# Two attention stages in loop turns of eight batches, and the causal cut of the bucketed one moved from a mask product to VectorE

## Chip, cores and metric

One core of a Trainium2 chip. The metric is the device time of the whole program in microseconds, as the median of several runs.

## What is computed

Input: 32 batches of 512 tokens of 256 channels, float32. Four parts run one after the other, each with a residual around a layer norm. In short:

```python
x = x + attn_a(_layernorm(x))   # bucketed attention of 16 heads, then a feed-forward part
x = x + ffn(_layernorm(x))      # router: top 2 of 8 experts, capacity, two products
x = x + attn_b(_layernorm(x))   # full attention of 16 heads with a linear position bias
x = x + ffn(_layernorm(x))

# in attn_a, per batch, buckets of 64 tokens, heads of 16 channels
kc = concat([previous bucket's k, own k]); vc = the same of v
scores = einsum('bnihd,bnjhd->bnhij', qb, kc) * scale
mask = (j < BUCKET) | (j - BUCKET <= i)
attn = softmax(where(mask, scores, -inf))
x = x + (attn @ vc) @ w_out + b_out
return x + gelu(_ln(x) @ w1 + b1) @ w2 + b2
```

So a query sees the 64 keys of the bucket before its own, and those of its own that aren't behind it.

## The kernel before, in words

Four phases follow one another: `phase_local` (attn_a with the first router), `phase_experts`, `phase_alibi` (attn_b with the second router), `phase_experts` again. The change is in `periods`, which both attention phases use, and in `phase_local`.

**Periods.** A period is one step of a software pipeline over batches: stage A (attention) of batch i, S (row maxima, values) of batch i + 1, F (norm, transposes, projections q and k) of batch i + 2, O (output product and feed-forward part) of batch i - 1, C (norm and router) of batch i - 2. Every engine runs its own copy of the same list, and the engines meet by semaphores. `periods` (L340) writes out periods -2 to 1, runs 13 turns of a loop over two periods (2 to 27), and writes out the rest.

**Units.** A period of the local phase has 49 units u. In units 0 to 39 stand the 40 score steps of the batch: 4 groups of four heads, 5 key tiles, 2 pairs of heads. A slot is two steps (one key tile of one group). Key tile 0 has 128 queries a head, tiles 1 to 3 have 192, tile 4 has 64 keys and 64 queries. `MISC` (L406) is a list written by hand of what else TensorE does in which unit, in banks 5 to 7; units 40 to 48 hold the feed-forward part (`f1`, `f2`), whose first product uses the bank of the transposed maxima (`mT`, 0) of unit 39.

**A score step** (`scores`, L844) is two products into one bank: the identity times a bfloat16 mask of 0 and -1e30, then keys times queries from stacks of 97 rows (six 16-row parts and the row of maxima). ScalarE takes the exponential into `pr` (two buffers). `products` (L857) multiplies `pr` with the values, one slot at a time, one unit after the slot's second step.

**Row maxima** (`maxima`, L872, on VectorE L743): 32 jobs a batch, each two products and two reductions against `mask_q`; the negated maxima go into the query stack as a row. VectorE takes all its work in program order: in unit 12 it waits for y (L788), which SyncE loads after the 12 transfers of `stack_half` (L533) and to which GpSimd adds a bias (L614); in units 27 to 29 it has the router's rank chain (L235 to L251).

```python
M.matmul(to, identb[0:nk, 0:nk], mask_k[0:nk, m0:m0 + nq]...broadcast_to([nk, 2, nq]),
         start=True, stop=False)
M.matmul(to, KS[p][0:STACK + 1, hp, kt * P:kt * P + nk], QS[p][0:STACK + 1, 2 * hp:2 * hp + 2, q0:q1],
         start=False, stop=True).then_inc(full[e], 1)
```

## Time and profile before

| | |
|---|---|
| median of 3 runs | 6507.45 us (6507.35 to 6511.43) |
| the profiled execution | 6514.27 us, of which the trace spans 6512.5 |
| local phase | from 0 to about 2900 us |
| second attention phase | from about 3500 to about 6000 us |
| TensorE, VectorE, ScalarE, GpSimd busy | 90%, 57%, 43%, 28% of the span |

Busy shares are means over pieces with different limits. The ends of matrix products are modelled, and they overlap, so the starts of neighbouring products tell more than their durations. "issue" behind an idle time means that the trace shows nothing that the engine waited for.

### The profile page before, as it was taken

Reading aid. Unit: us, or ns where it says so; the run is one execution under the profiler, and the core shown is the slowest. Engines: PE = TensorE matmul, PEld = TensorE weight load, DVE = VectorE, ACT = ScalarE, POOL = GpSimd, SP = SyncE. Lnnn points to the kernel's source line nnn. Section 1 sums busy time; section 2 is a strip of 40 time slices with the busy share of each in tenths; the row PEclk is TensorE's granted clock in tenths of the full one; section 3 lists DMA queues with packets and bytes.
Section 4 is the critical chain, followed back from the end, with each engine's and each line's share of the span. In section 5 each row is a group of like instructions: output and inputs, shape, how many; then the busy total and the mean of one; then the engine's idle time right before and its main releaser. Section 6 shows DMA issues by size and latency. Waiting matters only on the chain. (4 is left out here: it accounts for less than half of the span.)

```text
span 6512.5 us, 116208 instructions
## 1 busy us (share of the span) xinstructions
PE 5891.5 (90%) x34564; PEld 3575.1 (55%) x34564; DVE 3737.2 (57%) x12379; ACT 2817.2 (43%) x5409; POOL 1791.0 (28%) x1622
## 2 busy tenths in 40 slices
PE   4999999999999999987976999999999999999699
PEld 2566666666666666656962344444444444443598
DVE  4455555555555555534434777666767677675354
ACT  1333344433334343332322555555555555555233
POOL 1122222222222222123541222222222222222354
PEclk7899999999999999998987989899989899998799
DMA  8554455545444454304664555555554444442255
GB/s 206 109 102 104 105 107 112 106 102 100 95 91 91 96 99 96 68 20 117 152 115 88 101 100 100 99 101 102 102 100 92 87 85 85 85 85 49 66 109 90
DMA packets 480359, 638.09 MB, mean 98 GB/s; under 512 B 59939, under 2 KB 301881, under 8 KB 479772
## 3 DMA queue, kind: packets, MB, share of 16 engines
q1 hardware_dynamic: 417024, 561.31, 42.6%
q0 software_dynamic: 61760, 68.44, 6.1%
q8 instruction: 339, 5.55, 0.4%
q14 instruction: 212, 1.74, 0.1%
q10 hardware_dynamic: 1024, 1.05, 0.1%
HBM read 342.11 MB, written 320.34 MB: 102 GB/s over the span
## 5 line engine op out<-in xcount | busy, mean ns | idle before, releaser
L1542 DVE TENSOR_REDUCE b_nm<-b_bank 128x1 f32<-128x512 f32 x2048 | 1300.6, 684 | 592.9 <-PE b_bank L1690 586.9
L1465 ACT ACTIVATE b_pr<-b_bank 128x512 f32<-128x512 f32 x2048 | 1115.9, 598 | 570.8 <-PE b_bank L1681 461.7
L743 DVE CUSTOM_DVE_ANT_0 l_bank<-l_bank,l_mask_q 128x192 f32<-128x192 f32 x2048 | 681.8, 386 | 809.1 <-PE l_bank L879 738.4
L1681 PE MATMUL b_bank<-b_QS,b_KS 53*128 53x512 f32 x2048 | 867.7, 507 | 130.4 <-ACT b_pr L1465 99.2
L1690 PE MATMUL b_bank<-b_KS,b_QS 52*128 52x512 f32 x2048 | 885.8, 499 | 99.3 <-DVE b_nm L1542 74.7
L651 ACT ACTIVATE l_pr<-l_bank 128x384 f32<-128x384 f32 (+2 forms) x1280 | 530.5, 424 | 639.1 <-PE l_bank L854 629.5
L1681 PEld LDWEIGHTS b_bank<-b_QS,b_KS 53*128 53x128 f32 x2048 | 346.4, 202 | 704.7 <-issue 359.9
L1617 PE MATMUL b_bank<-b_pr,b_VP 128*32 128x512 f32 x4096 | 629.5, 691 | 0.3
L854 PE MATMUL l_bank<-l_QS,l_KS 97*128 97x384 f32 (+2 forms) x1280 | 525.4, 417 | 0.0
L956 PE MATMUL l_bank<-l_nT,l_w 128*128 128x512 f32 x1024 | 494.6, 606 | 28.8 <-ACT l_mT L639 22.2
L639 ACT ACTIVATE l_parts<-l_bank,l_bf 128x512 f32<-128x512 f32 x256 | 175.9, 687 | 703.9 <-PE l_bank L956 703.9
L889 PE MATMUL l_bank<-l_w,l_parts 128*128 128x256 f32 x2048 | 479.1, 379 | 0.0
L889 PEld LDWEIGHTS l_bank<-l_w,l_parts 128*128 128x128 f32 x2048 | 389.7, 190 | 149.0 <-issue 107.6
L1690 PEld LDWEIGHTS b_bank<-b_KS,b_QS 52*128 52x128 f32 x2048 | 363.7, 199 | 192.0 <-DVE b_nm L1542 156.0
L879 PE MATMUL l_bank<-l_KS,l_QS 96*128 96x192 f32 x2048 | 425.1, 310 | 45.2 <-DVE l_nm L743 22.9
L852 PE MATMUL l_bank<-l_mask_k,l_identb 128*128 128x384 bf16 (+2 forms) x1280 | 389.4, 304 | 57.0 <-ACT l_pr L651 22.0
L287 POOL DMA_INDIRECT d_queue<-b_z,b_idx x256 | 253.2, 989 | 558.4 <-DVE b_idx L251 484.5
L879 PEld LDWEIGHTS l_bank<-l_KS,l_QS 96*128 96x128 f32 x2048 | 324.1, 197 | 145.7 <-issue 80.6
L1246 PE MATMUL e__bank<-e_w2p,e_h 128*128 128x256 f32 x3072 | 384.4, 285 | 0.7 <-DVE e_h L1188 0.7
L1232 PE MATMUL e__bank<-e_xT,e_w1p 128*128 128x512 f32 x1536 | 365.4, 394 | 11.7 <-DVE e_xT L1177 11.7
L1246 PEld LDWEIGHTS e__bank<-e_w2p,e_h 128*128 128x128 f32 x3072 | 372.7, 192 | 1.2 <-DVE e_h L1188 1.1
L1232 PEld LDWEIGHTS e__bank<-e_xT,e_w1p 128*128 128x128 f32 x1536 | 287.8, 190 | 70.0 <-issue 12.5
(229 smaller groups left out, 8939.4 us busy)
## 6 DMA issues: line engine op xcount, KB each, us to landing
l_QS<-d_q_parts SPq DMA_DIRECT2D x384, 128.0 KB, 7.3
l_KS<-d_k_parts SPq DMA_DIRECT2D x384, 128.0 KB, 7.8
b_QS<-d_q_parts SPq DMA_DIRECT2D x384, 128.0 KB, 6.7
b_KS<-d_k_parts SPq DMA_DIRECT2D x384, 128.0 KB, 7.2
e_x<-d_queue SPq DMA_DIRECT2D x64, 520.0 KB, 4.9
d_q_parts<-l_parts SPq DMA_DIRECT2D x64, 512.0 KB, 2.7
d_k_parts<-l_parts SPq DMA_DIRECT2D x64, 512.0 KB, 2.7
d_q_parts<-b_parts SPq DMA_DIRECT2D x64, 512.0 KB, 2.8
```

Of the source, the lines that this page charges most:

```text
L651: A.activation(pr[0:nk, slot % 2, 2 * e:2 * e + 2, 0:nq], bank[e][0:nk, 0:2 * nq].rearrange("p (h q) -> p h q", h=2), ACT.Exp).then_inc(fr ...
L743: ins = V.tensor_tensor_reduce(of_head, of_head, mask_q[:], 1.0, -3e38, ALU.add, ALU.max, nm[:, t, 2 * hp + e:2 * hp + e + 1])
L854: M.matmul(to, KS[p][0:STACK + 1, hp, kt * P:kt * P + nk], QS[p][0:STACK + 1, 2 * hp:2 * hp + 2, q0:q1], start=False, stop=True).then_inc( ...
L879: ins = M.matmul(bank[at][:, e * QW:(e + 1) * QW], QS[p][0:STACK, 2 * hp + e, t * P:(t + 1) * P], KS[p][0:STACK, hp, t * P:t * P + QW], st ...
L889: ins = M.matmul(bank[5 + q][:, t % 2 * C:(t % 2 + 1) * C], G[m % 4][:, t * P:(t + 1) * P], w2[:, m, :], start=m == 0 and t % 2 == 0, stop ...
L1232: ins = M.matmul(bank[k][:], w1[at][:, wp, c, m * P:(m + 1) * P], xT[:, xp, c, :], start=(c, wp, xp) == parts[0], stop=(c, wp, xp) == part ...
L1246: ins = M.matmul(bank[k][:, t % 2 * C:(t % 2 + 1) * C], h[:, hp, m, t * P:(t + 1) * P], w2[at][:, wp, m, :], start=(m, hp, wp) == parts[0] ...
L1465: A.activation(pr[:, slot % 2, 2 * (u % 2) + s, :], bank[k][:], ACT.Exp).then_inc(free[k], 1)
L1542: V.tensor_reduce(nm[:, k % TT, to:to + 1], bank[at][:], AX.X, ALU.max, negate=True).then_inc(free[at], 1)
L1617: ins = M.matmul(outputs[32 * s:32 * s + 32, :], VP[p][:, kt, HG * g + s, :], pr[:, slot % 2, s, :], start=kt == 0, stop=kt == TT - 1)
L1681: M.matmul(bank[k][:], of_parity(KS[p], s, ROWS + 1)[:, hp, kt * P:(kt + 1) * P], of_parity(QS[p], s, ROWS + 1)[:, hp, :], start=True, sto ...
L1690: M.matmul(bank[at][:], of_parity(QS[p], e, ROWS)[:, hp, t * P:(t + 1) * P], of_parity(KS[p], e, ROWS)[:, hp, :], start=True, stop=True).t ...
```

## The change

The loop over periods has turns of eight periods in both attention phases, three turns (periods 2 to 25), with two more periods written out behind it. In the local phase the mask product goes. In its place the stacks of keys and queries get four more rows: a key carries a 1 in the row of its bucket's number modulo 4, a query a 0 in the rows of the two buckets that it may see and -2^100 in the others. What is left, the causal half of the own bucket, is cut after the exponential: VectorE takes the smaller of `pr` and 3e38 and multiplies by a mask of 0 and 1, in place, once a slot and for four heads at a time (`cut_causal`). `pr` has three buffers, the products of a slot come two units later, and TensorE waits for the cut in place of the exponential.

```diff
-    with engine.Fori(1, NB // 2 - 2) as j:
-        for p in range(2):
-            period(2 * j + p, p, ALL_STAGES)
-    for i in range(NB - 4, NB + 2):
+    with engine.Fori(0, (NB - 8) // UNROLL) as j:
+        for q in range(UNROLL):
+            period(UNROLL * j + (2 + q), q % 2, ALL_STAGES)
+    for i in range(NB - 6, NB + 2):
         period(i, i % 2, stages(i))
...
-    pr, oT = sb("pr", [P, 2, HG, QW]), sb("oT", [P, NG, T])
+    pr, oT = sb("pr", [P, 3, HG, QW]), sb("oT", [P, NG, T])
...
-            pool.dma_start(KS[p][STACK:STACK + 1, :, :], a["c_one"]).then_inc(S["casts"], 16)
+            pool.dma_start(KS[p][STACK:ROWS, :, :], a["c_class_k"]).then_inc(S["casts"], 16)
+            pool.dma_start(QS[p][STACK + 1:ROWS, :, :], a["c_class_q"]).then_inc(S["casts"], 16)
...
-                        after(act, S["pv_done"], NG * NKT * i + slot - 1)
+                        after(act, S["pv_done"], NG * NKT * i + slot - 2)
...
-                if u in (11, 21, 31, 41) and "A" in on_now:
+                if u in (13, 23, 33, 43) and "A" in on_now:
...
+        def cut_causal(i, p, slot):
+
+            q0, q1, m0 = queries_of(slot % NKT)
+            nk, nq = min(P, KPAD - slot % NKT * P), min(q1 - q0, P - m0)
+            for e in range(2):
+                dve.wait_ge(free[e], JA.drained(i, ("st", 2 * slot + e)))
+                apart(dve, S["dve_passed"])
+            buf = (slot + 2 * p) % 3
+            V.scalar_tensor_tensor(pr[0:nk, buf, :, 0:nq], pr[0:nk, buf, :, 0:nq], 3e38,
+                                   causal[0:nk, m0:m0 + nq].unsqueeze(1).broadcast_to([nk, HG, nq]),
+                                   ALU.min, ALU.mult).then_inc(S["pr_masked"], 1)
+
         def period(i, p, on_now):
             n = i + 2
             for u in range(STEPS + FT + 1):
+                if "A" in on_now and u % 2 == 0 and 0 < u <= STEPS:
+                    cut_causal(i, p, u // 2 - 1)
...
-            M.matmul(to, identb[0:nk, 0:nk], mask_k[0:nk, m0:m0 + nq].unsqueeze(1).broadcast_to([nk, 2, nq]),
-                     start=True, stop=False)
-            M.matmul(to, KS[p][0:STACK + 1, hp, kt * P:kt * P + nk], QS[p][0:STACK + 1, 2 * hp:2 * hp + 2, q0:q1],
-                     start=False, stop=True).then_inc(full[e], 1)
+            M.matmul(to, KS[p][0:ROWS, hp, kt * P:kt * P + nk], QS[p][0:ROWS, 2 * hp:2 * hp + 2, q0:q1],
+                     start=True, stop=True).then_inc(full[e], 1)
...
-            for e in range(2):
-                pe.wait_ge(free[e], JA.drained(i, ("st", 2 * slot + e)))
+            pe.wait_ge(S["pr_masked"], NG * NKT * i + slot + 1)
...
-                if "A" in on_now and u % 2 == 1 and 0 < u // 2 <= NG * NKT:
-                    products(i, p, u // 2 - 1)
+                if "A" in on_now and u % 2 == 1 and 1 < u // 2 <= NG * NKT + 1:
+                    products(i, p, u // 2 - 2)
```

On VectorE, in the looped code of the local phase, units 25 to 28: the split of the last projection (`l_parts`), a job of row maxima (two reductions, each with its read of the accumulator), and the start of the rank chain. Before:

```order
L768 SCALAR_TENSOR_TENSOR l_parts<-l_bank,l_bqk,l_parts 128x512
L743 ISA l_bank,l_nm<-l_bank,l_mask_q 128x192
L743 ISA l_nm 128x1
...
L235 TENSOR_TENSOR l_rank<-l_bank,l_carry 128x32
L91 REGISTER_ALU
L237 TENSOR_TENSOR l_carry<-l_bank,l_carry 128x8
L238 TENSOR_TENSOR l_slot<-l_rank,l_base 128x32
L91 REGISTER_ALU
L242 TENSOR_TENSOR l_prod<-l_o,l_rank 128x32
```

Now:

```order
L788 SCALAR_TENSOR_TENSOR l_parts<-l_bank,l_bqk,l_parts 128x512
L741 REGISTER_ALU
L744 SCALAR_TENSOR_TENSOR l_pr<-l_pr,l_causal 128x4x128
L763 ISA l_bank,l_nm<-l_bank,l_mask_q 128x192
...
L235 TENSOR_TENSOR l_rank<-l_bank,l_carry 128x32
L91 REGISTER_ALU
L237 TENSOR_TENSOR l_carry<-l_bank,l_carry 128x8
L238 TENSOR_TENSOR l_slot<-l_rank,l_base 128x32
L91 REGISTER_ALU
L741 REGISTER_ALU
L744 SCALAR_TENSOR_TENSOR l_pr<-l_pr,l_causal 128x4x128
L242 TENSOR_TENSOR l_prod<-l_o,l_rank 128x32
```

A cut (L744) stands ahead of the maxima and another between two steps of the rank chain; whatever is behind one waits for it.

On TensorE, units 4 to 6 of the same code (`l_oT` are the transposes of the output of the batch before). Before:

```order
L852 MATMUL l_bank<-l_mask_k,l_identb 128x384
L854 MATMUL l_bank<-l_QS,l_KS 128x384
L974 REGISTER_ALU
L932 ISA
L934 MATMUL l_bank<-l_ident,l_oT 128x128 x4
L852 MATMUL l_bank<-l_mask_k,l_identb 128x384
L854 MATMUL l_bank<-l_QS,l_KS 128x384
L868 MATMUL l_bank<-l_pr,l_VP 32x192 x4
L877 REGISTER_ALU
L879 MATMUL l_bank<-l_KS,l_QS 128x192 x2
```

Now:

```order
L872 MATMUL l_bank<-l_QS,l_KS 128x384
L991 REGISTER_ALU
L949 ISA
L951 MATMUL l_bank<-l_ident,l_oT 128x128 x4
L872 MATMUL l_bank<-l_QS,l_KS 128x384
L881 ISA
L885 MATMUL l_bank<-l_pr,l_VP 32x128 x4
L894 REGISTER_ALU
L896 MATMUL l_bank<-l_KS,l_QS 128x192 x2
```

A score is one product, and the products with the values in unit 5 are those of slot 0 (128 queries), no longer those of slot 1 (192).

## Rows read from the trace of the kernel before

**Rows 1.** The page's first part: busy us, share of the span, instructions.

```profile
PE 5891.5 (90%) x34564; PEld 3575.1 (55%) x34564; DVE 3737.2 (57%) x12379; ACT 2817.2 (43%) x5409; POOL 1791.0 (28%) x1622
```

**Rows 2.** Stretches: length; busy PE, PEld, DVE, ACT, POOL; granted clock; DMA share; GB/s.

```profile
290.89:2545.02 2254.13, 2170.34 (x13990) 1448.47 (x13989) 1247.21 (x5878) 888.74 (x1793) 531.13 (x546) 0.99 0.49 100
2373.64:2545.02 171.38, 167.01 (x1077) 112.28 (x1078) 95.27 (x451) 67.17 (x137) 40.98 (x42) 0.99 0.48 94
...
2545.02:2723.81 178.79, 168.49 (x1077) 112.22 (x1076) 95.95 (x453) 68.39 (x138) 40.83 (x42) 0.98 0.47 87
3670.40:5740.88 2070.48, 1905.02 (x9938) 840.21 (x9934) 1449.87 (x3406) 1151.33 (x2158) 585.33 (x546) 0.91 0.50 96
...
5740.88:5894.73 153.85, 142.79 (x768) 61.53 (x764) 111.19 (x263) 88.15 (x166) 45.00 (x42) 0.93 0.48 87
```

**Rows 3.** Waits of TensorE from 465.5 to 2545 us: total, times, longest.

```profile
PE l_bank L852 <- issue: 18.9, 12, 1.9
...
PE l_bank L162 <- DVE l_y L788: 11.8, 12, 1.3
PE l_bank L920 <- issue: 8.0, 10, 1.2
```

**Rows 4.** Timeline of TensorE at a jump back in the second attention phase.

```profile
4307.32 0.79 PE L1681 MATMUL b_bank<-b_QS,b_KS 53*128 53x512 f32 x2 [3.56 <-issue]
```

**Rows 5.** Timeline of one local batch: from the end of the one before to y.

```profile
1418.21 0.69 DVE L802 TENSOR_TENSOR l_res<-l_bank,l_res 128x512 f32<-128x512 f32 x1 [0.25 <-PE l_bank L889]
...
1428.21 0.40 SPq L533 DMA_DIRECT2D l_y<-d_x  x1
...
1437.66 2.37 POOL L614 TENSOR_TENSOR l_y<-l_y,l_bo 128x1024 f32<-128x1024 f32 x1 [9.18 <-DMA l_y<-d_x]
...
1440.14 0.69 DVE L788 TENSOR_TENSOR l_y<-l_bank,l_y 128x512 f32<-128x512 f32 x1 [5.41 <-POOL l_y L614]
```

**Rows 6.** Timeline of TensorE: mask and score, then two products of maxima.

```profile
1508.64 0.33 PE L852 MATMUL l_bank<-l_mask_k,l_identb 128*128 128x384 bf16 x1
...
1508.98 0.37 PE L879 MATMUL l_bank<-l_KS,l_QS 96*128 96x192 f32 x2
1509.19 0.62 PE L920 MATMUL l_bank<-l_wqkv,l_hT 128*128 128x256 f32 x2
```

**Rows 7.** The line L1114: ns min/median/max on VectorE.

```profile
L1114 DVE TENSOR_TENSOR e_w2p<-e_w,e_w2p x16: 1219/1225/1225, 2981.6 to 6440.8; 128x1024 fp32r<-128x1024 f32 x16
```

**Rows 8.** A stretch of the same batch, columns as in rows 2.

```profile
1418.90:1434.80 15.90, 15.90 (x127) 11.93 (x126) 13.92 (x62) 6.95 (x16) 4.19 (x8) 1.00 0.99 137
```

**Rows 9.** Timeline of VectorE: the read that ends the last maxima of unit 37.

```profile
1470.02 0.14 DVE L743 DVE_READ_ACCUMULATOR2_ANT l_nm<- 128x1 f32 x1
```

**Rows 10.** Waits of VectorE from 1440.1 to 1470.2 us.

```profile
DVE l_bank L743 <- PE l_bank L879: 2.9, 3, 2.2
DVE l_parts L768 <- ACT l_parts L673: 2.4, 4, 1.2
DVE l_lg L187 <- PE l_bank L272: 1.2, 1, 1.2
```

**Rows 11.** Timeline of VectorE and GpSimd in one of the last batches.

```profile
2892.95 2.34 POOL L620 TENSOR_TENSOR l_res<-l_res,l_bf 128x1024 f32<-128x1024 f32 x1 [0.54 <-DMA l_res<-in_x]
2893.09 2.25 DVE L199 TENSOR_TENSOR l_eq<-l_eq,l_rev 128x32 f32<-128x32 f32 x1
```

**Rows 12.** Timeline of GpSimd in the batch from 1417.93 us.

```profile
1447.27 2.35 POOL L620 TENSOR_TENSOR l_res<-l_res,l_bf 128x1024 f32<-128x1024 f32 x1
1458.70 2.37 POOL L622 TENSOR_TENSOR l_res<-l_res,l_y 128x1024 f32<-128x1024 f32 x1 [9.07 <-DVE l_rows L154]
```

**Rows 13.** Stretches before and in a drop of the granted clock.

```profile
1554.80:1558.20 3.40, 2.67 (x26) 1.75 (x23) 1.50 (x9) 1.83 (x5) 0.00 (x0) 1.00 1.07 148
1558.20:1561.60 3.40, 3.40 (x4) 1.14 (x4) 0.61 (x4) 0.77 (x1) 0.17 (x1) 0.50 1.09 124
```

**Rows 14.** Timeline of TensorE in the first batch behind the local loop.

```profile
2565.47 1.44 PE L944 MATMUL l_bank<-l_wo,l_nT 128*128 128x256 f32 x3 [3.78 <-issue]
```

More of the change, by code:

```diff
@@ L381 @@
 HALF_DMAS = 12
+CLASSES = 4
 NKT, QW = 5, 3 * BUCKET
@@ L648, in period @@
                     if e == 0:
[L649 removed]
+                        after(act, S["pv_done"], NG * NKT * i + slot - 2)
                     act.wait_ge(full[e], JA.turn(i, ("st", u)))
[L651 removed]
+                    A.activation(pr[0:nk, buf, 2 * e:2 * e + 2, 0:nq],
                                  bank[e][0:nk, 0:2 * nq].rearrange("p (h q) -> p h q", h=2), ACT.Exp).then_inc(free[e], 1)
@@ L708, in _ @@
         dve.wait_ge(S["weights"], LOADED)
-        V.tensor_copy(identb[:], ident[:])
         V.tensor_copy(mask_q[:], masks[:, 0, :])
-        V.tensor_copy(mask_k[:], masks[:, 1, :])
+        V.tensor_copy(causal[:], masks[:, 1, 0:P])
         V.tensor_copy(w["tri"][:], trif)
@@ L868, in products @@
                 ins = M.matmul(outputs[32 * s:32 * s + 32, q0:q1], VP[p][0:nk, kt, HG * g + s, :],
-                               pr[0:nk, slot % 2, s, 0:nq], start=kt == 0, stop=kt == NKT - 1, skip_group_check=True)
+                               pr[0:nk, (slot + 2 * p) % 3, s, 0:nq], start=kt == 0, stop=kt == NKT - 1, skip_group_check=True)
             ins.then_inc(S["pv_done"], 1)
@@ L1757, in shape_constants @@
     qb, qi = b, j
-    mask_k = np.where((qb == kb + 1) | ((qb == kb) & (kj <= qi)), f(0), none)
-    c = {"c_ident": np.eye(P, dtype=f), "c_masks": np.stack([mask_q, mask_k], 1).astype(f)}
+    causal = ((qb == kb + 1) | ((qb == kb) & (kj <= qi))).astype(f)
+    c = {"c_ident": np.eye(P, dtype=f), "c_masks": np.stack([mask_q, causal], 1).astype(f)}
     c["c_tri"] = (q[:, None] <= q[None, :]).astype(f)
@@ L1766, in shape_constants @@
     c["c_spare"] = np.broadcast_to((NB * T + 1 + q[:, None]).astype(f), (P, TT)).copy()
-    c["c_one"] = np.ones((1, NPAIR, KPAD), f)
+    key_of, query_of = np.arange(KPAD) // BUCKET, np.arange(T) // BUCKET + 1
+    classes = np.arange(CLASSES)
+    own = key_of[None, :] % CLASSES == classes[:, None]
+    c["c_class_k"] = np.concatenate([np.ones((1, NPAIR, KPAD), f), np.broadcast_to(own[:, None, :], (CLASSES, NPAIR, KPAD)).astype(f)])
+    seen = (query_of[None, :] - classes[:, None]) % CLASSES <= 1
+    c["c_class_q"] = np.broadcast_to(np.where(seen, f(0), f(-2.0 ** 100))[:, None, :], (CLASSES, NH, T)).copy()
     def cut(v):
```

14 lines of the change are left out of this document (8 added, 6 removed).

## The prediction

> **What bounds the kernel now.** I read the page's first part [rows 1]: TensorE is the busiest engine at 90%. I call the local attention stage L and the second attention stage B. VectorE stands at 57% over the span, and the reader may take that for room; it isn't yet an answer, because it averages over pieces of a batch in which VectorE is idle. The table by stretches [rows 2] gives the prices: the 26 looped batches of L take 2254.1 us, those of B 2070.5 us. The last two looped batches of L have no jump between or behind them and take 171.4 us together, 85.7 each; the two unrolled ones of B take 153.9, 76.9 each.
>
> Then the waits of TensorE. At 12 jumps back in L it stands for 18.9 us before the first mask product, at 10 of them for another 8.0 us a moment later, both times for nothing that the trace shows [rows 3]. In B a jump shows as 3.56 us [rows 4].
>
> Last, one L batch from 1417.93 us, which has no jump at its start. Its beginning hangs on a transfer: VectorE closes the batch before at 1418.21 (0.69 us), SyncE issues its transfers in order and reaches that of y at 1428.21, GpSimd waits for it and adds the bias from 1437.66 for 2.37 us, and VectorE, idle for 5.41 us, goes on at 1440.14 [rows 5]. TensorE waits for that sum in 12 of 24 batches, 11.8 us in all [rows 3].
>
> **The jumps.** The loops have 13 turns of two batches, so 12 jumps; now 3 turns of eight, 2 jumps. Ten go in each stage. Price in L: 2254.1 less 26 x 85.7 = 25.9, over 12: 2.2 us. Price in B, against the mean 76.9 of the two unrolled batches: 2070.5 - 1999.9 = 70.6, over 12: 5.9 us. Gains: 22 us and 59 us. From below: only the idle time before the first product goes, 1.6 a jump in L and 3.6 in B, together 52 us. Above: an unrolled batch of B that is 1 us cheaper than this pair's mean would give 8.0 a jump, 80 us there. The order of work inside a batch isn't changed in B.
>
> **The mask product.** Forty go in each batch of L (24 of 384 columns, 8 of 256, 8 of 128). The 0.33 us of one is not what it costs, as it overlaps the score behind it. By starts: mask and score of 384 columns hold TensorE from 1508.64 to 1508.98, 0.34 us; two products of 192 columns in the same number format hold it from 1508.98 to 1509.19, 0.21 [rows 6]. So the mask costs 0.13, at least 0 and at most 0.34: 40 x 0.13 = 5.2 us of TensorE a batch. If TensorE were the bound throughout, 32 x 5.2 = 166 us would go. The 101 rows of the new stack in place of 97 cost no columns.
>
> **The cuts.** VectorE gets 20 new instructions a batch, one a slot: 12 of 512 elements, 8 of 256, both inputs in SBUF. Nearest row: 1024 elements, both inputs in SBUF, 1.225 us [rows 7]. Half and a quarter are 0.61 and 0.31. These are the low ends, since a start is paid each time; the high end is 0.69 for the long one, which the sum of y takes for 512 with one input in PSUM [rows 5]. I take 0.61 and 0.34, as a start mostly lies beside the instruction before. That is 10 us a batch. Whether it is hidden is decided by pieces.
>
> *To the sum of y.* VectorE works 13.9 of the 15.9 us up to 1434.8 and then waits [rows 8]. Cuts 0 to 5 add 3 us and end before 1440.1. The y transfer, issued by SyncE in the same order as before, doesn't come sooner; so this part neither gains nor loses, and what masks TensorE saves in it becomes a longer wait for y.
>
> *From the sum of y to the last row maxima that the feed-forward part needs* (1440.14 to 1470.16, 30.0 us [rows 5, 9]). The transposes of the maxima (unit 39) must be copied out of the bank that the first feed-forward product needs, so this is a hard end. Within it VectorE waits 2.9 us for products of maxima, 2.4 for ScalarE and 1.2 for the router's logits [rows 10]: 6.5 us, so its own work is 23.5. Cuts 6 to 17 lie in it, 8 x 0.61 + 4 x 0.34 = 6.2: 29.7 us, as much as the whole stretch now. **VectorE becomes the bound**, and the 5.2 us of masks become TensorE's waits. The order rows of the change show cuts ahead of maxima and in the middle of the rank chain.
>
> *The shared port.* In the last batches of L, where the phases shift, a router instruction of 32 elements, both inputs in SBUF, takes 2.25 us, three times the 0.69 of 512 elements [rows 5]: it begins when GpSimd has just begun one of its sums of 2.34 us, and ends with it [rows 11]. The Trainium skill ("SBUF — State Buffer", Who interferes with whom) states it as a rule: a VectorE instruction with two SBUF inputs and a GpSimd one that reads SBUF exclude one another for a whole instruction. The trace agrees, by the rows just named. Without such blocking the next 1.7 us would be 0 and the whole sum -73; I go by the rows. GpSimd's last sum starts 0.2 us after h2 is ready and takes 2.37 [rows 12]; one maxima job (0.6) and the split of a projection (0.7) lie between h2 and cut 12, so cut 12 waits 1.3. The sum at 1447.27 [rows 12] comes 1.6 us after the statistics; cut 8 just gets ahead of it, and the router's first comparison of two SBUF inputs then waits for its end, some 0.4 more than VectorE would have waited for the logits anyway. 29.7 + 1.7 = 31.4 against 30.0: 1.4 us a batch more. The last slot's products move from the attention part into the feed-forward part, where TensorE is full: 0.2. Sum 1.6 x 32 = 51 us slower.
>
> *The clock.* More idle time for TensorE can drop its clock. In the stretch from 1558.2 the granted clock is 0.50 (1.2 GHz), after a stretch in which TensorE was busy for 2.67 of 3.40 us, and 4 products start in it where 26 started in the one before [rows 13]. Such a stretch costs half its length, 1.7 us. None or each batch are the ends; I take one batch in five, 11 us, since waits of over a microsecond in L today are followed by it seldom (clock 0.99 over the loop [rows 2]).
>
> Other edits: two more loads at the start, once; ScalarE's exponentials wait for a slot freed one later of three buffers, so no longer; copies of outputs move two units with the products. I cost these at 0; uncovered, the loads would be about one landing, some 9 us as y's [rows 5], once.
>
> **Sum.** -22 - 59 + 51 + 11 = -19 us. On the profiled execution (6514.3, of which the trace spans 6512.5) that is 6495; it stands 7 us above the median of the runs, so against 6507.5 I forecast **6488**.
>
> **Rivals.**
> 1. *The clock decides, slower.* In the last third of the attention part TensorE would be idle about half the time while it waits for cuts, and the feed-forward part, where nothing covers it, would start at 1.2 GHz. Price 1.7 to 3.4 us in every batch: 54 to 109 us in place of 11. Time 6531, up to 6586. It decides from some 0.9 us a batch. For it: B, with shorter waits, has a clock of 0.91 [rows 2]. Against: L's products keep the clock through waits of 1.3 to 2 us at jumps. The Trainium skill ("TensorE: Matmul & The Clock Gate", HAM oscillation) says that waits before each tile's work can throttle the engine at each tile; by that, this rival would hold. Chance 0.27.
> 2. *VectorE has room.* No collision with GpSimd and cuts at the low end: 29.7 or less, nothing gained or lost on L's batches. 6507 - 22 - 59 - 10 = 6416. Against it stand rows 11. Chance 0.18.
> 3. *Masks are the gain.* TensorE stays the bound and the whole 5.2 us come back: 6507 - 81 - 166 = 6260. Needs y some microseconds sooner; chance 0.04.
> 4. *Longer code loses.* The two L batches behind the loop, run as straight code, take 178.8 us against 171.4 for the two before them, with one stop of 3.78 us for nothing shown [rows 2, 14]. If all 24 looped batches behaved so, 3.7 x 24 = 89 us come on top: 6577. The Trainium skill ("Runtime: NRT & Kernel Launch", Instruction fetch mechanics) speaks for long straight code, since fetch is sequential and a taken branch breaks it; the two L batches inside and behind a turn at 85.7 agree. Chance 0.06.
>
> **Numbers.** Forecast 0.45, with its own range 6450 to 6525. A measurement of this kernel can tell about 0.2%, 13 us, from no change. Of the forecast's 0.45 I give 0.27 to faster, 0.13 to the same, 0.05 to slower; rivals 2 and 3 are faster (0.22), rival 1 is 0.21 slower and 0.06 the same, rival 4 slower 0.04, else divided. Rounded: faster 0.50, same 0.20, slower 0.30. The range 6410 to 6560 holds the forecast, rival 2 and the lower half of rival 1; it leaves out under 2 in 10.
>
> **What the changed profile would show.** Two jumps left in each stage, with no idle time before the first score elsewhere; L batches of about 87.3 us, B batches near 77. VectorE in L without a wait between the sum of y and the last maxima, some cuts of over 1.5 us beside GpSimd's sums; TensorE waiting for cuts in units 27 to 37. L batches under 85 us would refute the bound on VectorE; half clock at the start of each feed-forward part would make rival 1 right; cuts all near 0.7 us would refute the collision.

## The result, and the profile after

The changed kernel takes 6681.32 us (median of 4 runs, 6678.56 to 6699.3) against 6507.4 us beside it: ratio 1.0264, 95% interval 1.0248 to 1.0281. The forecast was 6488, the range 6410 to 6560. It is slower by 174 us, and the profiled execution's span went from 6512.5 to 6676.8 us.

The page's first part, of the changed kernel (as [rows 1]):

```profile
PE 5929.7 (89%) x33284; PEld 3589.4 (54%) x33284; DVE 4078.4 (61%) x13018; ACT 2818.3 (42%) x5409; POOL 1845.6 (28%) x1624
```

TensorE makes 1280 products fewer and is busy for 38 us longer. That is the sign of a slower clock. The table by stretches, of the 26 batches that answer to those of [rows 2], in L and in B:

```profile
294.89:2714.43 2419.54, 2208.44 (x12951) 1464.54 (x12949) 1524.12 (x6398) 891.74 (x1793) 575.46 (x546) 0.90 0.48 93
3857.10:5909.26 2052.16, 1909.07 (x9936) 840.80 (x9933) 1451.49 (x3407) 1151.10 (x2158) 585.45 (x546) 0.91 0.51 96
```

L went from 86.7 to 93.1 us a batch and its clock from .99 to .90. Over the 26 batches that is 165 us, nearly the whole loss. B gained 18 us of the 59 forecast.

TensorE's waits from 480 to 2440 us (21 batches) of the changed kernel: total, times, longest. The rows of the jumps [rows 3] are gone, and the cuts stand first:

```profile
PE l_bank L885 <- DVE l_pr L744: 69.2, 73, 2.2
PE l_bank L162 <- DVE l_rows L801: 27.5, 21, 1.3
```

VectorE is not full before the sum of y. The timeline of the batch from 855.50 us, which answers to [rows 5]:

```profile
876.20 2.37 POOL L620 TENSOR_TENSOR l_y<-l_y,l_bo 128x1024 f32<-128x1024 f32 x1 [9.02 <-DMA l_y<-d_x]
...
878.69 0.69 DVE L808 TENSOR_TENSOR l_y<-l_bank,l_y 128x512 f32<-128x512 f32 x1 [4.27 <-POOL l_y L620]
```

Nor is it full behind it, where the prediction said that it would have no wait. These are the stretches from the sum of y to the last row maxima before the feed-forward part, columns as in [rows 2]: first of the batch of [rows 5] in the kernel before, then of the batch just shown in the changed one.

```profile
1440.14:1470.16 30.02, 28.08 (x228) 16.71 (x228) 21.64 (x99) 15.56 (x36) 9.62 (x8) 1.00 0.47 133
878.69:911.45 32.76, 28.09 (x204) 16.77 (x204) 28.51 (x112) 15.66 (x36) 9.43 (x7) 0.90 0.51 126
```

Over 25 middle batches, from the timelines, VectorE's own time in this stretch grew from 21.7 to 28.7 us, about what the cuts and the collision were forecast to add. The stretch grew from 30.9 to 35.1 us, and VectorE is idle for 6.3 us of it (9.2 before).

The collision that the prediction described is there, in each of the 21 batches. Timeline of GpSimd, VectorE and TensorE in one of them:

```profile
524.71 2.35 POOL L628 TENSOR_TENSOR l_res<-l_res,l_y 128x1024 f32<-128x1024 f32 x1 [9.40 <-DVE l_rows L154]
...
525.73 1.88 DVE L744 SCALAR_TENSOR_TENSOR l_pr<-l_pr,l_causal 128x512 f32<-128x512 f32 x1
...
527.75 0.53 PE L885 MATMUL l_bank<-l_pr,l_VP 128*32 128x192 f32 x8 [2.03 <-DVE l_pr L744]
```

In such batches the clock falls behind this wait. Stretches of the batch from 760.22 us, columns as in [rows 2]. A wait of 2.0 us for the cut lies mostly in the first row:

```profile
803.00:806.40 3.40, 1.85 (x28) 1.07 (x26) 3.40 (x9) 1.98 (x5) 2.35 (x1) 1.00 0.14 52
806.40:809.80 3.40, 2.91 (x20) 2.12 (x24) 2.85 (x14) 0.66 (x2) 0.00 (x0) 0.50 0.43 145
809.80:826.90 17.10, 16.64 (x83) 9.05 (x80) 8.98 (x43) 7.63 (x15) 8.55 (x8) 0.50 0.91 148
```

TensorE is busy for 1.85 of 3.40 us, then has 1.2 GHz for 20.5 us, until the feed-forward part is under way. The prediction's drop lasted 3.4 us [rows 13]. From the granted clock of the trace I counted where it falls in 25 middle batches of L, from the fourth on. The half clock holds for 443 us in all: 61 us from falls in units 9 and 10, 65 in unit 19, 191 in unit 29 (17 falls), 106 in unit 31 (8 falls), 20 in units 16 and 17. Each of the 25 batches has one of the falls in units 29 and 31. The kernel before has 27 us of half clock.

### The profile page after: what moved, and what is told of

The parts are those of the page before. It is cut to its first block and busy times, and to the rows that moved or that the text cites. A ratio compares the mean times of both kernels' runs of the same rounds, so it can differ in the third digit from the quotient of the medians.

```text
span 6676.8 us, 114602 instructions
## 1 busy us (share of the span) xinstructions
PE 5929.7 (89%) x33284; PEld 3589.4 (54%) x33284; DVE 4078.4 (61%) x13018; ACT 2818.3 (42%) x5409; POOL 1845.6 (28%) x1624
## 5 line engine op out<-in xcount | busy, mean ns | idle before, releaser
L872 PE MATMUL l_bank<-l_QS,l_KS 101*128 101x384 f32 (+2 forms) x1280 | 576.6, 470 | 40.3 <-ACT l_pr L658 20.6
L973 PE MATMUL l_bank<-l_nT,l_w 128*128 128x512 f32 x1024 | 518.3, 631 | 24.1 <-ACT l_mT L645 12.2
L896 PE MATMUL l_bank<-l_KS,l_QS 96*128 96x192 f32 x2048 | 462.3, 332 | 47.1 <-DVE l_nm L763 24.1
L885 PE MATMUL l_bank<-l_pr,l_VP 128*32 128x192 f32 (+2 forms) x5120 | 355.4, 354 | 112.3 <-DVE l_pr L744 95.5
L896 PEld LDWEIGHTS l_bank<-l_KS,l_QS 96*128 96x128 f32 x2048 | 363.1, 220 | 159.2 <-issue 93.2
L744 DVE SCALAR_TENSOR_TENSOR l_pr<-l_pr,l_causal 128x512 f32<-128x512 f32 (+2 forms) x640 | 405.0, 638 | 40.7 <-DVE l_slot L238 10.0
```

Source lines behind the costliest of these rows:

```text
L872: M.matmul(to, KS[p][0:ROWS, hp, kt * P:kt * P + nk], QS[p][0:ROWS, 2 * hp:2 * hp + 2, q0:q1], start=True, stop=True).then_inc(full[e], 1)
L896: ins = M.matmul(bank[at][:, e * QW:(e + 1) * QW], QS[p][0:STACK, 2 * hp + e, t * P:(t + 1) * P], KS[p][0:STACK, hp, t * P:t * P + QW], st ...
```

## The experiments

Two questions: how much of the 174 us is the cuts' own time and how much the clock, and what makes the clock fall. Theory 1 is VectorE as the bound plus the clock, theory 2 the long turns, theory 3 TensorE's own queue. Each result is a ratio to the kernel before on the same chip. "L" and "B" are the 26 batches as above, us a batch, with the granted clock of that stretch, from one profiled execution of each kernel. In thirteen of these kernels B is the same code (turns of eight, no zero products in B), and its 26 batches take from 2045.6 to 2062.5 us, 2054 in the mean: a difference of under 17 us in B between two runs tells nothing.

| run | median us | ratio (95%) | L, clock | B, clock |
|---|---|---|---|---|
| before (first profile) | 6507.4 | 1 | 86.7, .99 | 79.6, .91 |
| after | 6681.3 | 1.0264 (1.0248 to 1.0281) | 93.1, .90 | 78.9, .91 |
| e1 turns of 8 alone | 6491.1 | .9967 (.9954 to .998) | 87.0, .99 | 79.2, .90 |
| e2 after, turns of 2 | 6707.8 | 1.0293 (1.0271 to 1.0316) | 92.9, .91 | 80.2, .90 |
| e3 after + zero products | 6559.8 | 1.0071 (1.0046 to 1.0096) | 89.1, .99 | 79.1, .91 |
| e4 after without cuts | 6490.5 | .9971 (.9957 to .9986) | 86.6, .97 | 78.8, .91 |
| e5 zero products, no cuts | 6480.5 | .9952 (.9934 to .997) | 86.5, .99 | 79.0, .91 |
| c1 short mask product | 6555.3 | 1.0062 (1.0049 to 1.0075) | 88.9, .96 | 78.9, .91 |
| e6 fill the cuts' waits | 6592.1 | 1.0113 (1.0097 to 1.0129) | 89.9, .97 | 79.2, .90 |
| e7 half cuts | 6648.8 | 1.0205 (1.0187 to 1.0222) | 92.8, .91 | 79.0, .91 |
| e8 GpSimd behind cut 12 | 6712.9 | 1.0303 (1.0279 to 1.0326) | 93.7, .89 | 79.3, .90 |
| e9 zero products, units 20 to 31 | 6636.3 | 1.0187 (1.0168 to 1.0205) | 91.8, .92 | 78.8, .91 |
| c2 full mask, later products | 6522.0 | 1.0019 (1.0004 to 1.0034) | 88.1, .98 | 78.7, .91 |
| c3 c2 + zero products in B | 6467.2 | .9925 (.9908 to .9942) | 88.2, .98 | 76.7, .98 |
| e10 cuts nobody waits for | 6649.5 | 1.0208 (1.019 to 1.0227) | 92.0, .90 | 78.9, .91 |
| e11 no cuts, old place | 6495.7 | .9974 (.9963 to .9986) | 86.3, .97 | 79.3, .90 |
| c4 e1 + zero products in B | 6438.6 | .9891 (.9877 to .9905) | 86.7, .99 | 76.8, .98 |
| c5 before + zero products in B | 6492.5 | .9973 (.9962 to .9983) | 86.9, .99 | 78.6, .96 |

### e1 and e2: the long turns

e1 is the kernel before with this edit; e2 is the changed kernel with it undone:

```diff
-    with engine.Fori(1, NB // 2 - 2) as j:
-        for p in range(2):
-            period(2 * j + p, p, ALL_STAGES)
-    for i in range(NB - 4, NB + 2):
+    with engine.Fori(0, (NB - 8) // UNROLL) as j:
+        for q in range(UNROLL):
+            period(UNROLL * j + (2 + q), q % 2, ALL_STAGES)
+    for i in range(NB - 6, NB + 2):
```

> The kernel before with one edit: the loop turns of both attention stages hold eight batches instead of two. Theory 1 (the loss sits in the first stage's cuts on VectorE and in TensorE's clock, and the longer turns are harmless): the first stage keeps its batches at a granted clock of .99 and its 24 looped batches lose about 22 us of jumps; the second stage gains what it gained in the changed kernel, 18 us, or the 59 that were forecast. Total 6430 to 6470. Theory 2 (longer loop bodies cost by themselves, rival 4 of the prediction): the first stage's batches are longer than before with no cut in them, 6520 or more. If the second stage again shows batches of 80 to 83 us without a jump, those come with the long turn and not with the new first stage.

> The changed kernel with the old loop turns of two batches. Theory 1: the first stage's batches keep their mean of 93 us and add a jump in every second one (2.2 us x 10 of the looped batches that are spared now), the second stage goes back to its 2070 us for 27 batches: 6700 to 6730. Theory 2: without the long turns the cuts do no harm, the first stage comes back to 87.7 us a batch or less, 6480 to 6560.

Theory 2 falls: the long turns do no harm in either kernel. By the medians they are worth 18 us (e1) and 26 (e2 less the changed kernel), by the ratios 21 and 19, of the 81 forecast. e2's total came as theory 1 said, though from B and not from L. e1's total of 6491 lies above the 6430 to 6470 of theory 1, so the jumps were mis-sized. In B the two executions with turns of two, 2070.5 and 2084.3 us, are 16 and 30 us above the mean of the thirteen with turns of eight. L gains nothing from ten jumps fewer: 87.0 us a batch against 86.7 in e1, 93.1 against 92.9 with cuts. From 480 to 2440 us TensorE waits 10.7 us in 11 times for y in the kernel before and 19.5 us in 20 in e1, and for the normalized rows of the router (`l_z`) 5.1 us in 11 and 9.5 in 21: much of what a batch saves at its start it loses again at these waits. The last pair of runs, c4 and c5, tells of B.

### e3, e4 and e5: the cuts and the clock apart

e3 puts a product of zeros where the old mask product was; e5 does so too and has no cuts, and e4 has neither (e4 and e5 leave the causal part of the own bucket out of the computation).

```diff
+            M.matmul(to, w["tri"][0:nk, 0:nk], nil[0:nk, 0:1].unsqueeze(1).broadcast_to([nk, 2, nq]),
+                     start=True, stop=False)
             M.matmul(to, KS[p][0:ROWS, hp, kt * P:kt * P + nk], QS[p][0:ROWS, 2 * hp:2 * hp + 2, q0:q1],
-                     start=True, stop=True).then_inc(full[e], 1)
+                     start=False, stop=True).then_inc(full[e], 1)
```

```diff
-                if "A" in on_now and u % 2 == 0 and 0 < u <= STEPS:
-                    cut_causal(i, p, u // 2 - 1)
...
-            pe.wait_ge(S["pr_masked"], NG * NKT * i + slot + 1)
+            for e in range(2):
+                pe.wait_ge(free[e], JA.drained(i, ("st", 2 * slot + e)))
```

> The changed kernel, cuts on VectorE as they are, but TensorE still makes a bf16 product of the old mask's size ahead of each score product, of zeros. That gives TensorE back the 5.2 us a batch that the change took from it. Theory 1a (the loss is VectorE's cuts plus a clock that falls because TensorE's idle share grew): the granted clock returns to .97 or more and the batch to 89 to 91 us, total 6560 to 6620, so faster than the changed kernel although it does more work. Theory 1b (the loss is in the waits for VectorE alone, whatever the clock): batches of 93 us as now, 6670 to 6700. Theory 3 (TensorE's queue bounds the batch even so): 5.2 us come on top, 98 us a batch, 6850.

> The changed kernel without its 20 cuts a batch: the causal part inside a block is left out of the computation (keys later in the query's own and previous block pass), and the products wait for the exps as before, two units later. Theory 1a: with the mask product gone and no cut, a batch is 87.4 - 5.2 = 82 to 84 us at a full clock, total 6340 to 6400; if the clock falls all the same because TensorE idles between exps, 85 to 87 us, 6430 to 6500. Theory 1b (VectorE's cuts are not what holds the batch): 91 to 93 us stay, 6620 to 6680.

> As the run with cuts and zero products, but without the 20 cuts a batch (the causal part is left out of the computation); products two units later stay. TensorE now has the work of the kernel before and VectorE too. The difference to the run with cuts and zero products (88.9 us a batch, 6559.8) is the price of the cuts alone at equal TensorE work: the forecast put it at 1.6 us a batch. Theory 1: 87.0 to 87.4 us a batch, 6490 to 6515, thus cuts 1.6 to 2 us. Theory 2 (the products two units later cost or give something by themselves): the total lies outside 6480 to 6520 although the work is that of the turns-of-eight run at 6491.

e3 is the central run. It does strictly more than the changed kernel, 40 products a batch that add nothing, and is 121 us faster. L's stretch in e3, then in e5:

```profile
294.58:2611.19 2316.61, 2186.17 (x13991) 1461.22 (x13989) 1528.93 (x6398) 896.93 (x1793) 578.26 (x546) 0.99 0.49 97
```

```profile
290.63:2540.04 2249.41, 2174.37 (x13990) 1445.41 (x13989) 1247.00 (x5878) 895.85 (x1793) 530.81 (x546) 0.99 0.49 100
```

Both have the old clock of .99. e3 came out as theory 1a said, at the low end of its range. e5's L lies .5 us under theory 1's range, so the cuts cost more than its 1.6 to 2 us. The half clock of the 25 batches goes from 443 to 54 us in e3. e3 less e5 is the price of the cuts while TensorE has its full work: 67.2 us over 26 batches, 2.6 a batch. The changed kernel less e3 is what the lower clock costs, net of the work that is gone (5.2 us a batch): 102.9 us, 4.0 a batch.

e4 shows what the mask product is worth with no cut in the way. The prediction expected nothing, theory 1a here up to 167 us (6340). It is 6490.5, as fast as e1. TensorE's waits in e4, from 480 to 2440 us, show where 5.2 us a batch went; in the kernel before the wait for y was 11.8 us in 24 batches [rows 3]:

```profile
PE l_bank L162 <- DVE l_y L806: 74.6, 23, 4.2
```

3.2 us a batch are now spent waiting for y, whose chain no edit touches. Theory 1a's first branch was wrong, its second (85 to 87 us, 6430 to 6500) has the number, and the prediction's step on y was right.

The four kernels together say more than any pair. With the work of the mask product on TensorE the cuts cost 79 us by the medians (e3 less e5), without it 191 (the changed kernel less e4). Taking that work away is worth nothing either way without cuts (e4 and e5, intervals overlap) and costs 121 us with them. So the loss isn't the sum of a price of the cuts and a price of the missing work; most of it comes only where both meet, and there the clock is .90.

### c1: a shorter mask product

The cuts go and the class rows stay; the causal part is a mask product over the first 128 query columns only. The computation is whole.

```diff
             M.matmul(to, KS[p][0:ROWS, hp, kt * P:kt * P + nk], QS[p][0:ROWS, 2 * hp:2 * hp + 2, q0:q1],
-                     start=True, stop=True).then_inc(full[e], 1)
+                     start=True, stop=False)
+            nm = min(nq, P - m0)
+            M.matmul(to[:, :, 0:nm], identb[0:nk, 0:nk], causal[0:nk, m0:m0 + nm].unsqueeze(1).broadcast_to([nk, 2, nm]),
+                     start=False, stop=True).then_inc(full[e], 1)
```

> The changed kernel with the cuts off VectorE and the causal part back on TensorE, but only over the 128 query columns in which it differs inside the classes (256 columns a product where the old mask had 384, so two thirds of the 5.2 us a batch are there). Full computation. Theory 1 (y on VectorE bounds a batch once TensorE has less than about 86 us, and the clock holds where TensorE keeps working): 85.5 to 87 us a batch, 6460 to 6495, at or a little under the run with turns of eight alone. If the clock goes by how little TensorE has to do, some batches fall to .94: 6500 to 6530. Theory 3 (TensorE's queue bounds): 1.7 us a batch gained, 6440.

It missed: 6555, slower than the kernel before. TensorE waits 40.8 us for y in 20 batches, against 18.3 in e5, and 22 of 25 batches fall to the half clock in unit 20. 18 of 25 fall in unit 15 too; the half clock holds for 160 us, against 38 in e5. Less work on TensorE made a longer wait for y, and the clock took back more than the work had cost. e4, with still less work, has .97 and 86.6 us; so the loss doesn't grow steadily with the work removed, and I can't give a rule for its size. c1 also has its mask product behind the score and not ahead of it, and no run keeps that apart from the shorter work.

### e6 and e9: zero products in part of the places

e6 puts two products of zeros ahead of 16 of a batch's 20 waits for a cut (all but the first of each head group), e9 the mask-sized ones in units 20 to 31 alone.

```diff
+            if kt > 0:
+                f0, f1, _ = queries_of(kt - 1)
+                for _ in range(2):
+                    M.matmul(outputs[:, f0:f1], w["tri"][:], nil[:, 0:1].broadcast_to([P, f1 - f0]),
+                             start=False, stop=False, skip_group_check=True)
             pe.wait_ge(S["pr_masked"], NG * NKT * i + slot + 1)
```

> The changed kernel, and ahead of each wait for a cut (69.2 us in 73 waits in the stretch of 21 batches) TensorE makes two bf16 products with zeros of 192 columns into the outputs, which add nothing: 16 x .16 = 2.6 us a batch that partly lie in the wait. Theory 1a (the clock falls because of TensorE's rest there, and the half clock is what cost 3.6 to 4.2 us a batch): the granted clock is .97 or more, a batch 88 to 90.5 us, 6530 to 6600. Theory 1b (the waits alone count): 93 us or more, 6680 to 6760. If the clock rises only part of the way (.93 to .95), the fall depends on more places than these waits.

> The changed kernel with the zero product ahead of the score product in units 20 to 31 only, 12 of 40, so 1.6 us a batch of added TensorE work in place of 5.2. If what TensorE does in the stretch before a fall decides it: the falls in units 29 and 31 (297 of the 443 us at half clock) mostly go, those in units 10 and 19 stay, a batch 89.5 to 91 us, 6590 to 6640. If it is the work of the whole batch: a third of the way to the run with all zero products, 6640. If neither: 6681 plus up to 50.

e6 came out as theory 1a: 2.6 us of zero products a batch took 89 us off the total, the clock is .97 and the half clock 139 us. In e9 the falls of units 29 and 31 shrank from 297 to 20 us, but 207 us of falls came up in units 33 to 35, and 6636 is what a third of the work would give. In this run a fall that is held off in one place comes a few microseconds later, where TensorE has no zero products.

### e7 and e8: the cut's length, and the collision

```diff
-            V.scalar_tensor_tensor(pr[0:nk, buf, :, 0:nq], pr[0:nk, buf, :, 0:nq], 3e38,
-                                   causal[0:nk, m0:m0 + nq].unsqueeze(1).broadcast_to([nk, HG, nq]),
+            V.scalar_tensor_tensor(pr[0:nk, buf, 0:2, 0:nq], pr[0:nk, buf, 0:2, 0:nq], 3e38,
+                                   causal[0:nk, m0:m0 + nq].unsqueeze(1).broadcast_to([nk, 2, nq]),
```

```diff
                 pool.wait_ge(S["h2_ready"], i)
+                if "A" in on_now:
+                    pool.wait_ge(S["pr_masked"], NG * NKT * i + 13)
```

> The changed kernel with each cut over two of the four heads (the causal part of the other two is left out): 20 cuts of half the elements, so VectorE has about 5 us a batch less, as many instructions and waits in number. Theory 1 (rate by VectorE's busy time up to the last maxima, clock by TensorE's waits): the waits for cuts shrink to under half and the clock comes back to .95 to .98: 87 to 89 us a batch, 6490 to 6570. Theory 2 (the number of instructions and their semaphores, not their length): 92 to 93 us stay, 6650 to 6680.

> The changed kernel with one wait more: GpSimd adds y to the residual rows only after cut 12 of the batch is done, so that this cut no longer runs beside it (it took 1.88 us in place of .69 in every batch, and the products of unit 29 waited for it). In the changed kernel 17 of the 25 middle batches fall to the half clock in unit 29 (191 us at it) and 8 in unit 31 (106 us), out of 443 us in all. Theory 1 with the collision as the seed: the cut takes .69 us, the falls in units 29 and 31 go, half clock drops to under 250 us, a batch to 90 to 91.5 us, 6610 to 6650. Rival (the falls come from TensorE having 5.2 us less to do, wherever it rests): the falls stay in units 29 to 31 or move to others, 6670 to 6690.

Theory 1 missed in both. In e8 the collision is gone; the 252 long cuts from 480 to 2440 us, first of the changed kernel, then of e8:

```profile
L744 DVE SCALAR_TENSOR_TENSOR l_pr<-l_pr,l_causal 128x512 f32<-128x512 f32 x252 | 198.4, 787 | 12.2 <-DVE l_slot L238 7.3 <-issue 0.7 <-ACT l_pr L658 0.6
```

```profile
L746 DVE SCALAR_TENSOR_TENSOR l_pr<-l_pr,l_causal 128x512 f32<-128x512 f32 x252 | 173.4, 688 | 11.4 <-ACT l_pr L660 5.5 <-DVE l_slot L238 1.7 <-issue 0.7
```

25 us over 21 batches are saved, 1.2 each, yet the batch is 93.7 us and the falls moved from units 29 and 31 to units 30 to 33 (331 us there). TensorE waits even longer for cuts, 83.0 us in place of 69.2. So the collision is real and its removal alone buys nothing: e8 at 6713 us is above the 6670 to 6690 of its rival, whose picture (the falls move) is what came. In e7 VectorE is busy for 108 us less over 26 batches, and L gains 6 us: the waits for cuts shrink to 31.4 us as theory 1 said, but the wait for y (41.5 us in 19 batches) takes over, and the clock stays at .91. That is theory 2's number, 92.8 us a batch and a total of 6649. So the loss doesn't follow the length of the cuts, and no run changes their number. No run has half cuts and no collision at once.

### e10 and e11: are the waits for the cuts the cause?

In e10 the cuts keep their place and size but read the mask table and write to a third buffer that nothing reads; the products go by the exponentials, in their old units. e11 is the same without cuts. Both leave the causal part out.

```diff
-            pe.wait_ge(S["pr_masked"], NG * NKT * i + slot + 1)
+            for e in range(2):
+                pe.wait_ge(free[e], JA.drained(i, ("st", 2 * slot + e)))
...
-            buf = (slot + 2 * p) % 3
-            V.scalar_tensor_tensor(pr[0:nk, buf, :, 0:nq], pr[0:nk, buf, :, 0:nq], 3e38,
+            buf = 2
+            if not isinstance(i, int) or NG * NKT * i + slot > 0:
+                dve.wait_ge(S["pr_masked"], NG * NKT * i + slot)
+            V.scalar_tensor_tensor(pr[0:nk, buf, :, 0:nq], mask_q[0:nk, 0:nq].unsqueeze(1).broadcast_to([nk, HG, nq]), 3e38,
```

> The changed kernel with its cuts on VectorE in their places and sizes, but from the mask table into a third buffer that nobody reads; the products go by the exps, at their old place (the causal part is left out of the computation). TensorE has 5.2 us a batch less than in the kernel before, VectorE 12.3 us more, and no wait for a cut. If the direct waits for cuts (3.3 us a batch) make the clock fall: granted clock .95 to .98, 87 to 89.5 us a batch, 6500 to 6580. If VectorE's lateness does it in any case: the waits turn up at y and at the rows of the norm, the clock stays at .90 to .92, 92 to 94 us, 6650 to 6700.

> As that run, without any cuts: TensorE 5.2 us a batch less than before, VectorE as before, products at their old place, turns of eight (the causal part is left out). Against the run without cuts and with products two units later (6490.5, .9971 of the kernel before). If the later products are worth nothing either way: .995 to .999. If they are good for the wait for exps: 1.001 or more. If they delay y, for which TensorE waits 3.2 us a batch there: .990 or less.

e10 is as slow as the changed kernel within 32 us and has its clock. TensorE's waits in e10, from 480 to 2440 us:

```profile
PE l_bank L900 <- DVE l_nm L766: 53.4, 40, 2.3
PE l_bank L162 <- DVE l_rows L804: 42.4, 22, 2.1
```

With nobody waiting for a cut, TensorE waits for the row maxima and the norm's rows, 95.8 us in place of the 96.7 for cuts and rows. So TensorE waits for VectorE by whatever instruction of it comes next, and the direct waits for cuts aren't the cause. The cuts of e10 still stand behind the exponentials in VectorE's order, but VectorE waits only 0.7 us for these ahead of its 258 long cuts. The half clock holds for 461 us in the 25 batches, mostly from falls in units 32 to 39. e11 answers to e4: .9974 and .9971, so without the mask product the later products are worth nothing either way.

### c2 to c5: what of it is usable, and where B's jumps went

c2 is e1 with three buffers, the products two units later and the mask product written with the triangle of ones as weights and the differences of the mask as values. c3 and c4 add zero products in B, to c2 and e1; c5 adds them to the kernel before. `outputs` is the bank in which the products of a head group add up.

```diff
+        def idle_product():
+            M.matmul(outputs[:], w["tri"][:], nil[:, 0:1].broadcast_to([P, T]), start=False, stop=False,
+                     skip_group_check=True)
...
+                if "A" in on_now and (u > 1 or "O" in on_now):
+                    for _ in range({1: 2, 5: 1, 23: 1, 25: 2, 31: 2}.get(u, 0)):
+                        idle_product()
                 if "A" in on_now:
                     score(i, p, u, 0)
+                if "A" in on_now and todo_max:
+                    for _ in range({9: 3, 14: 1, 21: 2, 28: 1}.get(u, 0)):
+                        idle_product()
```

> The kernel before with the two parts of the change that the runs showed harmless or good: turns of eight batches, and products two units after their exps with three buffers of weights. The mask product stays whole on TensorE (its weights are the triangle of ones and its values the differences of the mask, which leaves the same sums and spares the identity its memory). Theory 1: as the run with zero products and no cuts, which has the same work on every engine: 85.9 us a batch, 6470 to 6490, so a little under turns of eight alone (6491) and .5% under the kernel before.

> As the run before, and in the second attention stage TensorE makes 15 bf16 products of zeros with 512 columns a batch (.21 us each, 3.2 us) into the open outputs ahead of the eight waits in which it rests in every batch (5.3 us in all; units 1, 5, 9, 14, 21, 23, 25, 28, 31). The falls to the half clock there begin in units 9, 21, 30 and 31. If the clock falls because of these rests: the granted clock of the stage goes from .91 towards 1, a batch from 79.1 to 75 to 77 us, 6390 to 6450. If the filler only adds work, 6500 to 6550. If the falls have another cause, the clock stays at .91 and the time is 6470 to 6530.

> The kernel before with turns of eight, and the zero products in the rests of the second stage; the first stage as it was. By the run with turns of eight (.9967) and the 54 us between the two runs with later products that differ only by the zero products (1.0019 to .9925): .988, 6435 to 6450, below every kernel so far.

> The kernel before with the same zero products in the second stage and turns of two as before. Zero products alone: if the clock is what bounds that stage, its 26 middle batches go from 79.6 to 78 or less, .991 to .995. Between this run and the one with turns of eight lies what the jumps are worth once the clock holds: theory (jumps' gain eaten by the clock before) 10 jumps x 3.5 to 5.9 = 35 to 59 us; rival (a jump is hidden in part by the engines that go on working) 10 to 20 us, as without the zero products.

B's stretch in c4, then TensorE's waits in B, in e1 and in c4 (each from its third batch to its 29th):

```profile
3667.57:5664.69 1997.12, 1906.87 (x10170) 844.21 (x10322) 1445.57 (x3404) 1148.68 (x2158) 585.15 (x546) 0.98 0.53 99
```

```profile
PE b_bank L1682 <- ACT b_pr L1466: 71.0, 155, 0.7
PE b_bank L1691 <- DVE b_nm L1543: 62.6, 104, 1.3
```

```profile
PE b_bank L1698 <- DVE b_nm L1545: 24.8, 79, 0.3
PE b_bank L1689 <- ACT b_pr L1467: 24.3, 55, 0.6
PE b_bank L1682 <- issue: 14.2, 78, 0.3
PE b_bank L1698 <- issue: 13.1, 52, 0.3
```

The last two rows stand at the zero products (L1682) and behind them: with these the rests shrink by some 57 us over 26 batches and don't vanish. The zero products, 15 a batch, lie in rests and don't lengthen the batch. The clock goes from .90 to .98, B loses 62 us against e1 (51 in c3 against c2), and c4 at 6438.6 us is 1.1% faster than the kernel before and the fastest of all, as forecast. c3's B came as forecast, its total (6467) missed as c2's had.

c5 missed: .9973 and 78.6 us in B, where .991 to .995 and 78 or less were expected. c4 against c5 was to be the jumps' worth with the clock held: 54 us, of which 47 in B. But the clock isn't held alike. Here is B's stretch in c5:

```profile
3690.54:5734.79 2044.25, 1930.83 (x10172) 851.90 (x10324) 1447.27 (x3407) 1150.60 (x2158) 585.35 (x546) 0.96 0.52 97
```

TensorE's stops for nothing shown before a score of B are 29.3 us in 12 times in c5 and 6.4 in 2 in c4, so 23 of the 47 us are the stops. The other 24 are TensorE's busy time, 1930.8 us against 1906.9 for the same products, and the half clock holds for 160 us in c5 and for 82 in c4 (from the granted clock of the traces). So with the zero products a spared jump brings its stop and some clock besides. Without them it is the other way round: e1's B has 26 us of stops less than the kernel before, TensorE is busy at half clock for 376 us against 336, which gives 20 us back, and B is 11 us shorter, less than its spread of 17. TensorE's 5.1 us of rests a batch (the two rows of e1 over 26 batches) are still there.

c2 missed: 1.0019 where e5, with the same work on each engine as far as I arranged it, gave .9952. It waits 31.8 us for y where e5 waits 18.3, and the half clock of the 25 batches is 89 us where e5 has 38. What differs is real mask values in place of zeros and 97 rows in place of 101, and they ran on different chips; which of them does it stays open. c2 is also slower than e1 (.9967), from which only the later products and the form of the mask product set it apart, so with the mask product on TensorE the later products aren't shown to be free.

## Why the prediction was wrong

**The jumps** (-22, -59; measured -18 to -26 together). The B price of 5.9 us was no price of a jump alone: it set the loop's mean, at a clock of .91, against two batches at .93 [rows 2]. The stops themselves came as in the estimate from below, 26 us less for ten jumps in B (28.9 to 2.8 in e1), and most of that the clock took back. In L waits for y and for the router's rows took the place of the stops. The failed step here: "the order of work inside a batch isn't changed in B", taken to mean that the rest stays as it is.

**The mask product** (5.2 us of TensorE, nothing gained). Right, and e4 shows it even without cuts: it becomes a longer wait for y. What I missed is that together with the cuts this isn't free.

**The cuts** (0.61 and 0.34; sum +51). Unblocked ones take .69 and .42 us, as in the rows above (688 ns) and for the 256 elements 418 ns. The high end, .69, was right for the long ones. The Trainium skill ("VectorE: DVE Perf Modes", The TRN2 errata) adds a fixed latency to each instruction that reads SBUF. The estimate from its row for SBUF to SBUF, (58 + elements) cycles at .96 GHz, is .59 and .33, which the rows show to be too low; the estimate from its formula for an fp32 `tensor_tensor` sum, (elements + 151) cycles, is .69 and .42, which they bear out for this operation. At equal TensorE work the cuts cost 2.6 us a batch (e3 less e5) where I had 1.4, and 77 us in the total (1.0071 less .9952, of 6510) where I had 51 with the last products. Of this, from the starts in the timelines of 25 batches, e3 against e5: 0.8 us lie before the second half of y is in, where I put 0; 1.8 between there and unit 39, where I put 1.4; none behind. The direction holds and the size was off by nearly half. The mechanism holds in part: with nobody waiting for a cut TensorE still waits for VectorE (e10), but VectorE "without a wait" in the second piece didn't come, as it is idle for 6.3 us there in the changed kernel and for 4.4 in e3. Its own work of 23.5 us was also read too high: it is busy for 21.6 us of the 30.0, and the listed waits of 6.5 us leave out the short gaps. With 21.6 the same sum gives 29.5 us, nothing lost, so 51 came near 77 partly by luck.

**The collision with GpSimd** (1.3 us at cut 12). In place and size as forecast, 1.88 against .69. As a term of the sum it isn't borne out: without it the kernel isn't faster (e8).

**The clock** (+11). This is the step that failed: "I take one batch in five", at 1.7 us each. Falls in units 29 and 31 came in 25 of 25 batches, and the half clock holds for 443 us in them. Measured 4.0 us a batch in L, 121 us in the total (the changed kernel less e3). Rival 1 had the mechanism and the sign, and even its upper end, 3.4 us a batch, was too low, since I took a half-clock stretch as 3.4 us long [rows 13]; that of 806.4 us holds for 20.5. The rival's rule of the Trainium skill ("TensorE: Matmul & The Clock Gate", HAM oscillation) agrees with the trace in that the clock falls in every one of these batches, though no wait for a cut is longer than 2.2 us. The Trainium skill ("TensorE: Matmul & The Clock Gate", A second HAM failure mode: psum-queue depth-cycling) also says that frequent small rests between groups of products let the clock go back and forth at a cost between bursts; B shows that too, .90 in e1, whose rests beside the jumps are of at most 1.3 us, and .98 when they are filled in part (c4). What I argued against rival 1, that L's products keep the clock through waits of 1.3 to 2 us, was true of a batch in which TensorE was otherwise full, and e3 has .99 with waits for cuts of up to 1.2 us. In the changed kernel TensorE no longer was full.

**Longer code loses** (rival 4) is refuted by e1, **VectorE has room** (rival 2) by e3 less e5.

The sum from the runs: turns -.33%, cuts +1.19%, clock +1.93% (1.0264 less 1.0071), and -.15% from e1 to e5, within their intervals. That is +2.64% as measured. The parts depend on the order: by way of e4 the missing work is +.19% and the cuts with the clock +2.93%. What tipped the clock in L, the missing work or the waits, doesn't divide: no cuts and less work keeps .97 (e4), cuts and full work keep .99 (e3), both together give .90. What in the cuts does it, their length or their number, is open (e7).

## What to carry to other kernels

Work taken from TensorE is worth nothing when another chain sets the batch, and may cost more than it weighs, since the rests it leaves can halve the clock for the work behind them. Ask of each removed product what TensorE does in that time; if the answer is to wait, price the clock first. Where a trace shows many sub-microsecond rests and a granted clock near .9, products of zeros into an accumulation that is open anyway, ahead of those waits, are a small edit that did no harm in three kernels (c3, c4, c5) and gave .8% here (c4 against e1: .9891 and .9967).

## What the runs showed of the hardware

- 40 bf16 products of zeros a batch, in the critical queue and not in a rest, made the changed kernel 121 us faster (e3); 15 in rests of B raised its clock from .90 to .98 (c4).
- In the changed kernel the half clock lasted 3.4 us after some falls and 10 to 20 us after 18 of the 25 in units 29 and 31. From 809.8 to 826.9 us it held while TensorE was busy for 16.64 of 17.10 us.
- A VectorE instruction on two SBUF inputs that starts beside a GpSimd sum of 2.35 us took 1.88 us in place of .69. Putting the two apart didn't make the kernel faster (6713 us against 6681).
- Turns of eight batches in place of two, four times the code in the loops, cost nothing in the two pairs of runs: TensorE's 12 stops for nothing shown before a score of B (28.9 us) became 2 (2.8 us in e1).
